# A decoder block with cross gate: vectors loaded as columns, x loaded by tiles on two queues, more dummies in front, and a new order of work

**Profile.** The page is one execution under the profiler, slowest core; times in us unless marked ns, Lnnn a source line. Parts: engine busy times, 40 slices in busy tenths (PEclk is TensorE's granted clock), DMA queues, the critical chain, the costliest instruction groups (busy, mean ns, idle before and its releaser), DMA issues.

```text
span 55.4 us, 1192 instructions; the slowest of 8 cores (53.5 to 55.4 us)
## 1 busy us (share of the span) xinstructions
PE 50.9 (92%) x439; PEld 42.0 (76%) x439; DVE 27.8 (50%) x120; ACT 22.8 (41%) x50; POOL 19.2 (35%) x29
## 2 busy tenths in 40 slices
PE   2997999999999999999999998999999999999900
PEld 1673964999678879876787867898999889998600
DVE  2107542305059949579969989473554303413030
ACT  0090005350383927956630889673044602222000
POOL 4401600000008938989982897600026000000000
PEclk9999999999999999999999999999999999999998
DMA  0497799899998520000000000000000000200002
GB/s 0 113 281 124 231 321 306 269 318 368 291 175 248 186 96 15 0 0 0 0 0 12 0 0 0 0 0 6 12 0 0 0 0 19 76 0 0 0 3 92
DMA packets 3203, 4.93 MB, mean 89 GB/s; under 512 B 375, under 2 KB 1918, under 8 KB 3198
## 3 DMA queue, kind: packets, MB, share of 16 engines
q1 hardware_dynamic: 2960, 4.46, 28.2%
q10 hardware_dynamic: 238, 0.40, 2.2%
HBM read 4.60 MB, written 0.26 MB: 88 GB/s over the span
## 4 chain that ended last, share of the span: by engine, by line
PE 85%; DMA 6%; ACT 1%; ACTq 1%; DVE 1%; issue 1%
PE turn_bank L295 14%; PE score_bank L366 11%; PE score_bank L275 8%; PE av_bank L307 7%; PE score_bank L374 7%; PE turn_bank L224 7%; DMA row<-in_rows 6%; PE turn_bank L374 6%; PE sum_bank L224 3%; PE sum_bank L207 3%; PE sum_bank L319 3%; PE sum_bank L328 3%; PE av_bank L259 3%; PE av_bank L199 2%; PE turn_bank L213 2%; PE score_bank L219 2%
## 5 line engine op out<-in xcount | busy, mean ns | idle before, releaser
L763 POOL TENSOR_TENSOR masked<-masked,top 128x512 f32<-128x512 f32 x12 | 12.4, 1051 | 13.0 <-DVE top L634 13.0
L634 DVE CUSTOM_DVE_ANT_0 masked<-score_bank,mask_bias 128x256 f32<-128x256 f32 x32 | 11.5, 418 | 3.9 <-PE score_bank L275 3.9
L500 ACT ACTIVATE probsT<-turn_bank 128x512 f32<-128x512 f32 x16 | 8.9, 594 | 5.4 <-PE turn_bank L295 5.4
L295 PE MATMUL turn_bank<-ident,masked 128*128 128x128 f32 x64 | 9.1, 278 | 0.2 <-ACT probsT L500 0.2
L295 PEld LDWEIGHTS turn_bank<-ident,masked 128*128 128x128 f32 x64 | 7.1, 141 | 2.4 <-issue 1.0
L366 PEld LDWEIGHTS score_bank<-tT,w 128*128 128x128 f32 x56 | 7.0, 192 | 0.2
L366 PE MATMUL score_bank<-tT,w 128*128 128x128 f32 x56 | 7.1, 275 | 0.0
L514 ACT ACTIVATE hid<-score_bank,col_b 128x128 f32<-128x128 f32 x11 | 3.6, 365 | 8.1 <-PE score_bank L366 8.1
L199 PE MATMUL av_bank<-blank 128*128 128x256 f16 x21 | 5.1, 418 | 1.1 <-DVE blank L582 1.1
L275 PE MATMUL score_bank<-k_all,q_own 32*128 32x256 f32 x64 | 4.8, 400 | 0.0
L199 PEld LDWEIGHTS av_bank<-blank 128*128 128x128 f16 x21 | 2.8, 143 | 2.1 <-DVE blank L582 1.1
(11 more groups left out here) (72 smaller groups left out, 60.1 us busy)
## 6 DMA issues: line engine op xcount, KB each, us to landing
w<-in_W1T SPq DMA_DIRECT2D x1, 1024.0 KB, 10.8
w<-in_W2T SPq DMA_DIRECT2D x1, 1024.0 KB, 15.0
late_rows<-in_rows SPq DMA_DIRECT2D x1, 384.0 KB, 13.0
wk<-in_WkT SPq DMA_DIRECT2D x1, 256.0 KB, 3.4
mask_in<-in_mask SPq DMA_DIRECT2D x1, 256.0 KB, 6.5
wq<-in_WqT ACTq DMA_DIRECT2D x1, 256.0 KB, 6.3
wv<-in_WvT SPq DMA_DIRECT2D x1, 256.0 KB, 6.6
ctx<-in_ctxT SPq DMA_DIRECT2D x1, 256.0 KB, 7.8
```

The lines of the kernel that those rows point to most:

```text
L295: last = pe.transpose(dst[:, j, k, :], masked[:, i % RING, j, k * P:(k + 1) * P], ident[:, :])
L500: act.activation(probsT[:, i % RING, :, :, :], src, ACT.Exp, scale=sign / ROOT).then_inc(exp_done, 1)
L634: dve.tensor_tensor_reduce(masked[:, ring, j, :], halves(score_bank[i % STRIPS])[:, j, :], mask_bias[:, t, :], 1.0, LOWEST, ALU.add, ALU.m ...
L763: pool.tensor_tensor(masked[:, ring, :, :], masked[:, ring, :, :], top[:, ring, :].unsqueeze(2).to_broadcast([P, DUO, S]), ALU.subtract).t ...
```

**Old kernel.**

| what | value |
|---|---|
| time, median of 3 runs | 57.22 us (57.1 to 57.53) |
| profiled execution: time, span of its slowest core | 57.14 us, 55.4 us |
| spans of the 8 cores | 53.5 to 55.4 us |
| PE busy | 50.9 us (92%) |
| DVE, ACT, POOL busy | 27.8 us (50%), 22.8 us (41%), 19.2 us (35%) |
| wk, wq: issue to landing (slowest core) | 3.4 us, 6.3 us |
| granted clock of TensorE, from 5 to 10 us: cores 3, 6, 7 | 1.00, 0.82, 0.71 |

**Task.**

```python
tgt1 = layer_norm(x, g1, be1)
q, k, v = (tgt1 @ W.T + b for W, b in ((Wq, bq), (Wk, bk), (Wv, bv)))   # 16 heads of 16
score = q @ k.T / sqrt(16) + (1 - mask) * -1e9
tgt = x + (softmax(score) @ v) @ Wo.T + bo
tgt = tgt + (memory @ Wg.T + bg)
tgt1 = layer_norm(tgt, g2, be2)
out = tgt + relu(tgt1 @ W1.T + b1) @ W2.T + b2
```

**Patch.** All vectors that are needed by channel (g1, be1, bq, bk, g2, be2, b1) are laid out by the host as columns and come by one load of 128 x 22 numbers, on ScalarE's queue behind the query weight. The value bias comes as a row broadcast to all partitions by a load. `turn_rows`, `spread_bv` and the copies out of PSUM go. Positions and channels are now laid out as consecutive blocks of 128 instead of interleaved, so that x, wq, wk, wv, the mask and the output are read and written in pieces of 1 KB instead of 2 KB. x comes as tile 0 on SyncE's queue and tile 1 on ScalarE's, where before each queue brought half of the partitions. The dummies in front go from 16 to 22, and of the five behind them one stays. wq is second on its queue instead of third; wv and wo go to ScalarE's queue. The orders of all four compute engines are changed from step 7 on.

```diff
-ROW_VECTORS = ("g1", "be1", "bq", "bk", "g2", "be2", "bv", "bo", "bg", "b2")
+COLUMN_VECTORS = ("g1", "be1", "bq", "bk", "g2", "be2", "b1")
+ROW_VECTORS = ("bv", "bo", "bg", "b2")
-WARM_UP = 16
+WARM_UP = 22
-    x_t, mask_t, out_t = (v.rearrange("(p t) d -> p t d", t=NT) for v in (x, mask, out))
+    x_t, mask_t, out_t = (v.rearrange("(t p) d -> p t d", p=P) for v in (x, mask, out))
...
         def _(sp):
-            sp.dma_start(x_in[0:P // 2, :, :], x_t[0:P // 2]).then_inc(x_loaded, 16)
-            sp.dma_start(wk[:, :, :], wkT.rearrange("(p k) n -> p k n", k=NK)).then_inc(wk_loaded, 16)
+            sp.dma_start(x_in[:, 0, :], x_t[:, 0, :]).then_inc(x_loaded, 16)
+            sp.dma_start(wk[:, :, :], wkT.rearrange("(k p) n -> p k n", p=P)).then_inc(wk_loaded, 16)
             sp.dma_start(mask_in[:, :, :], mask_t).then_inc(mask_loaded, 16)
-            sp.dma_start(wv[:, :, :], wvT.rearrange("(p k) n -> p k n", k=NK)).then_inc(wv_loaded, 16)
             sp.dma_start(ctx[:, :, :], ctxT.rearrange("(p k) n -> p k n", k=NK)).then_inc(ctx_loaded, 16)
             sp.dma_start(wg[:, :, :], wgT.rearrange("(p k) n -> p k n", k=NK)).then_inc(wg_loaded, 16)
-            sp.dma_start(wo[:, :, :], woT.rearrange("(k p) n -> p k n", p=P)).then_inc(wo_loaded, 16)
...
-            sp.dma_start(col_b1[:, :], cols).then_inc(b1_loaded, 16)
...
             keep_warm(WARM_UP)
-            turn_rows()
-            keep_warm(3)
             turn_x(0)
-            spread_bv()
+            keep_warm(1)
             turn_x(1)
-            keep_warm(2)
...
             turn_scores(7)
-            gate(1)
+            turn_scores(8)
+            scores(3, 0)
+            scores(3, 1)
             apply_v(1, 0)
             apply_v(1, 1)
-            scores(3, 0)
-            scores(3, 1)
-            turn_scores(8)
-            project_outputs(0, 0)
+            gate(1)
             turn_scores(9)
             turn_scores(10)
+            project_outputs(0, 0)
+            turn_scores(11)
             project_outputs(0, 1)
-            turn_scores(11)
             turn_scores(12)
-            turn_scores(13)
             apply_v(2, 0)
             apply_v(2, 1)
+            turn_scores(13)
+            turn_scores(14)
             turn_normalized(0)
-            turn_scores(14)
             turn_scores(15)
             first_layer(0, 0)
+            first_layer(0, 1)
             apply_v(3, 0)
             apply_v(3, 1)
+            first_layer(0, 2)
...
         def _(act):
-            act.dma_start(x_in[P // 2:P, :, :], x_t[P // 2:P]).then_inc(x_loaded, 16)
-            act.dma_start(row[:, :], rows[0:N_ROWS, :]).then_inc(rows_loaded, 16)
-            act.dma_start(wq[:, :, :], wqT.rearrange("(p k) n -> p k n", k=NK)).then_inc(wq_loaded, 16)
+            act.dma_start(x_in[:, 1, :], x_t[:, 1, :]).then_inc(x_loaded, 16)
+            act.dma_start(wq[:, :, :], wqT.rearrange("(k p) n -> p k n", p=P)).then_inc(wq_loaded, 16)
+            act.dma_start(col[:, :], cols).then_inc(cols_loaded, 16)
+            act.dma_start(wv[:, :, :], wvT.rearrange("(k p) n -> p k n", p=P)).then_inc(wv_loaded, 16)
+            act.dma_start(bv_row[:, :], rows[R_BV:R_BV + 1, :].to_broadcast([P, D])).then_inc(bv_loaded, 16)
+            act.dma_start(wo[:, :, :], woT.rearrange("(k p) n -> p k n", p=P)).then_inc(wo_loaded, 16)
...
             def copy_xt(t):
-                dve.wait_ge(cols_copied, 1)
+                dve.wait_ge(cols_loaded, 16)
                 dve.wait_ge(xt_turned, t + 1)
...
             first_normalize(0)
-            copy_cols()
             first_normalize(1)
...
             maximum(10)
+            maximum(11)
             turn_outputs(0)
             invert_sums(0)
             divide_outputs(0)
+            maximum(12)
+            maximum(13)
+            turn_outputs(1)
             turn_back(0)
-            maximum(11)
-            turn_outputs(1)
             invert_sums(1)
+            maximum(14)
             divide_outputs(1)
-            maximum(12)
             turn_back(1)
-            maximum(13)
-            maximum(14)
+            maximum(15)
             add_residual(0)
             second_norm(0)
-            maximum(15)
```

More of the change, by code:

```diff
@@ L41 @@
 K_PARTS = (0, 1, 0, 1)
-COLUMN_VECTORS = ("b1",)
-ROW_VECTORS = ("g1", "be1", "bq", "bk", "g2", "be2", "bv", "bo", "bg", "b2")
[L47 to L51, removed]
+COLUMN_VECTORS = ("g1", "be1", "bq", "bk", "g2", "be2", "b1")
+C_G1, C_BE1, C_BQ, C_BK, C_G2, C_BE2, C_B1 = range(0, 2 * len(COLUMN_VECTORS), 2)
+N_COLS = C_B1 + NF
+ROW_VECTORS = ("bv", "bo", "bg", "b2")
+R_BV, R_BO, R_BG, R_B2 = range(len(ROW_VECTORS))
 SUB_ON_SCALAR = (2, 6, 10, 14)
-WARM_UP = 16
+WARM_UP = 22
 def build(nc, x, ctxT, mask, wqT, wkT, wvT, woT, wgT, w1T, w2T, cols, rows, eye, select, out):
-    x_t, mask_t, out_t = (v.rearrange("(p t) d -> p t d", t=NT) for v in (x, mask, out))
+    x_t, mask_t, out_t = (v.rearrange("(t p) d -> p t d", p=P) for v in (x, mask, out))
     with ExitStack() as stack:
@@ L75, in build @@
         w1, w2 = sb("w1", [P, NK, FF]), sb("w2", [P, NF, D])
-        row, col, col_b1 = sb("row", [N_ROWS, D]), sb("col", [P, 4 * N_TURNED]), sb("col_b1", [P, NF])
-        bv_row, late_rows = sb("bv_row", [P, D]), sb("late_rows", [P, 3, D])
+        col, bv_row, late_rows = sb("col", [P, N_COLS]), sb("bv_row", [P, D]), sb("late_rows", [P, 3, D])
         ident, zeros = sb("ident", [P, P]), sb("zeros", [P, P])
@@ L86, in build @@
         var1, rstd1 = sb("var1", [P, NT]), sb("rstd1", [P, NT])
-        xhat = sb("xhat", [P, NT, NK, P])
+        xhat = sb("xhat", [P, NT, D])
         xT = sb("xT", [P, NK, S])
@@ L116, in build @@
         xt_bank = [[score_bank[0], score_bank[1]], [score_bank[2], score_bank[3]]]
-        cols_bank, bv_bank = sum_bank, turn_bank[1]
         q_bank, k_bank = turn_bank
@@ L128, in column @@
         def column(c, k):
-            return col[:, c + k * N_TURNED:c + k * N_TURNED + 1]
+            return col[:, c + k:c + k + 1]
         def of_tile(t):
@@ L135, in strip @@
             return slice(r * STRIP, (r + 1) * STRIP)
[L137 to L142, removed]
+        (x_loaded, cols_loaded, bv_loaded, mask_loaded, ctx_loaded, wq_loaded, wk_loaded, wv_loaded, wo_loaded, wg_loaded,
+         w1_loaded, late_rows_loaded, w2_loaded) = (
+            sem(f"{n}_loaded") for n in ("x", "cols", "bv", "mask", "ctx", "wq", "wk", "wv", "wo", "wg", "w1", "late_rows",
+                                         "w2"))
         blank_set, parity_set, bias_q_done = (sem(n) for n in ("blank_set", "parity_set", "bias_q_done"))
@@ L199, in keep_warm @@
                     pe.matmul(av_bank[:, 0:D], blank[:, 0:P], blank[:, :], start=True, stop=True)
[L201 to L214, removed]
             def turn_x(t):
+                if t == 0:
+                    pe.wait_ge(ident_done, 1)
                 pe.wait_ge(xhat_done, t + 1)
                 for k in range(NK):
-                    last = pe.transpose(xt_bank[t][k][:, 0:P], xhat[:, t, k, :], ident[:, :])
+                    last = pe.transpose(xt_bank[t][k][:, 0:P], xhat[:, t, k * P:(k + 1) * P], ident[:, :])
                 last.then_inc(xt_turned, 1)
@@ L236, in first_keys @@
                     pe.wait_ge(wk_loaded, 16)
-                    pe.wait_ge(bv_copied, 1)
                 else:
@@ L245, in other_queries @@
             def other_queries():
-                pe.wait_ge(cols_copied, 1)
                 project(other_q_bank[:, S:S + P], wq, 0, of_tile(1))
@@ L318, in gate @@
                 for k in range(NK):
-                    pe.matmul(halves(sum_bank)[:, t, :], ctx[:, k, :].rearrange("p (n t) -> p t n", t=NT)[:, t, :], wg[:, k, :],
+                    pe.matmul(halves(sum_bank)[:, t, :], ctx[:, k, of_tile(t)], wg[:, k, :],
                               start=t == 0 and k == 0, stop=False, skip_group_check=True)
@@ L410, in _ @@
             turn_scores(7)
-            gate(1)
+            turn_scores(8)
+            scores(3, 0)
+            scores(3, 1)
             apply_v(1, 0)
             apply_v(1, 1)
-            scores(3, 0)
-            scores(3, 1)
-            turn_scores(8)
-            project_outputs(0, 0)
+            gate(1)
             turn_scores(9)
             turn_scores(10)
+            project_outputs(0, 0)
+            turn_scores(11)
             project_outputs(0, 1)
-            turn_scores(11)
             turn_scores(12)
-            turn_scores(13)
             apply_v(2, 0)
             apply_v(2, 1)
+            turn_scores(13)
+            turn_scores(14)
             turn_normalized(0)
-            turn_scores(14)
             turn_scores(15)
             first_layer(0, 0)
+            first_layer(0, 1)
             apply_v(3, 0)
             apply_v(3, 1)
+            first_layer(0, 2)
             second_layer(0, 0)
             project_outputs(1, 0)
-            first_layer(0, 1)
             project_outputs(1, 1)
             second_layer(0, 1)
```

(73 more changed lines are left out.)

**Estimate beforehand.** TensorE was taken to bound the kernel, so an earlier start of the first queries should reach the end: 57.2 - 1.8 (earlier queries) + 0.1 (new order) = 55.5 us, range 54.3 to 56.8 us.

**After the run.** The kernel now needs 2.5% more time.

The changed kernel takes 58.56 us (median of 4 runs, 58.28 to 59.11) against 57.22 us before: the ratio is 1.025, with a 95% interval of 1.014 to 1.035.

The account below looks back on a forecast made before the run.

Parts of the forecast that it names:

- What bounds the kernel: From the first queries TensorE is busy but for one 0.2 us wait, so time saved ahead of them should reach the end.
- What leaves the front: Ahead of the first queries, turned vector rows (1.84 us), spread value bias (1.22 us) and dummies go; queries possible at about 7.7 us.
- When the columns land: Query weight and columns both estimated to land at 7.5 to 8.5 us, so queries start near 8.3 instead of 10.06 us.
- way to the other side: Columns in tiny packets land only at about 10.5 us, TensorE idles, its clock drops: 57.9 us; slower by over 1% given 0.07.
- The clock: TensorE's clock drops after idling for late columns (0.71 granted from 5 to 10 us on a core that waited); not in the sum.
- counter case: The late-column case: landing at about 10.5 us, TensorE idle, clock dropping, 57.9 us in all.
- The new order: In the score stage, small waits on VectorE or ScalarE, taken as 0.1 us of cost.
- The smaller pieces: In the front, the query weight comes in packets of half the size, weighed in the 7.5 to 8.5 us landing estimate.
- The sum: Whole kernel: 57.2 us, less 1.8 for earlier queries, plus 0.1 for the order, gives 55.5 us.

**Why the prediction was wrong.**

The prediction was 55.5 us (54.3 to 56.8), 1.8 us less; the kernel took 58.56 us.

**What bounds the kernel: right.** TensorE is the bound from the first queries to the end, and what the front gains or loses reaches the end. In one execution of the changed kernel the core that got its columns at 7.5 us ended after 52.0 us, and one that got them at 10.2 us after 57.3.

**What leaves the front: right.** The turned rows (1.84 us), the spread value bias (1.22 us) and four dummies are gone. The second transposes of x end at 7.1 us, and queries at about 7.7 us would have been possible, as forecast. (Its own terms for this, the tile at 7.0, 0.4 for transposes and 0.46 for a copy, come to 7.9; the sum did not use them, as the loads were taken to come later.)

**When the columns land: wrong, and the step that failed.** The prediction put query weight and columns at 7.5 to 8.5 us. The weight, issued 1.1 us earlier than before, landed at 6.2 to 8.2 us, so no later than forecast; the columns landed between 7.5 and 10.3 us, on five of eight cores behind 9 us, and the queries of the slowest core started at 10.73 us instead of the forecast 8.3. Eight cores draw at once and the slowest one counts. The estimate named the 128 pieces but gave both loads the same time, so it took 10 KB behind 256 KB for nearly free. Late columns were only its way to the other side, at 10.5 us with 57.9 us in all: that mechanism is what happened, at 10.2 us and 58.56 us, and a slower kernel had a chance of 0.07.

**The main cause** of the slower time is thus the column load: its 128 pieces of 80 bytes run in competition with the large pieces of SyncE's queue and land 7.5 to 10.3 us into the kernel. TensorE waits up to 3.7 us for them, and on the six cores that waited 2.6 us or more it then ran at half speed for some microseconds. Three runs show it. Holding SyncE's later loads back until the columns were there brought them in by 6.0 to 7.5 us, 0.2 us behind the query weight instead of 1.3 to 3.2, and the time to 55.24 us, 3.5% faster than the kernel before on that chip. Leaving the column load out, with all other traffic kept, started the first queries at 7.0 to 7.9 us instead of 8.1 to 10.8. Putting it ahead of the query weight gained nothing (58.82 us): the columns were early, but the weight then landed at 9.5 to 10.7 us. So the load takes 1.3 to 3.2 us from its queue wherever it stands while the other queue is full.

Why few bytes cost so much is argued, not shown: that the small pieces take turns with the large ones of the other queue fits these three runs, but no row shows single turns, and that busy DMA engines delay small pieces in some other way is not ruled out. The Trainium skill, "DMA: Bandwidth & Descriptors", section "Queues, rings and completion order", says that a DMA engine goes round between the queues that have work for it, packet by packet, a packet holding several pieces. By that rule a packet of tiny pieces brings few bytes for its turn. The traces fit it, as the columns took 1.3 to 3.2 us beside a full second queue and 0.2 us beside an empty one; how many pieces go into a turn they do not show.

**The clock: left out of the sum, and one gain not seen.** The prediction gave the lost clock a place only in its counter case. On the slowest core the granted clock was 0.50 from 10 to 16 us, after TensorE had stood still for 3.6 us, and the stretch from the first queries to the first scores took 5.39 us. On the two cores that had waited only 0.9 and 1.8 us it took 2.82 us. With 14 dummies put into the wait it took 2.82 us on seven of the eight cores, on one of them although 2.5 us of idle time were left; the kernel as a whole still took 58.73 to 62.53 us, and in five of the seven runs some cores ran at a mean clock of 0.85 to 0.86, for a cause that stays open. The kernel before needed 3.9 to 5.0 us for the stretch. So the change, had its columns come in time, would have gained 1.7 us here that the prediction's sum did not have (2.82 against 4.56 us on the slowest core, with the other queue held back); with the columns late it lost 0.8 us instead.

The Trainium skill, "TensorE: Matmul & The Clock Gate", Part 1, says that the array falls to 1.2 GHz when idle and reaches 2.4 GHz when kept busy. The traces agree that one level is about half the other: the 14 dummies in the wait took 1.7 us (0.12 us each), where the first 22 took 4.9 us (0.22 us each).

**The new order: right in sign, mis-sized.** The changed order of work in the four compute engines was put at 0.1 us and costs 0.5 us: from the first turned scores to the last result every core took 34.3 us before and 34.8 us after, and with the orders alone put back 34.3 again. TensorE now waits 0.4 to 0.5 us for the second norm.

**The smaller pieces: a doubt that was not needed.** The prediction named pieces of half the size as a reason for late loads. With the layout in pieces of 2 KB put back alone the columns landed at 9 to 10 us as before and the kernel took 58.71 us.

**The sum.** On the slowest core: 0.67 us later to the first queries, 0.83 us for slower projections, 0.14 us in the first scores, 0.47 us for the order, 2.11 us in all; the measured medians differ by 1.34 us, as the landings vary from run to run. Against the forecast of 1.8 us less and 0.1 us for the order, 2.4 us were missed at the start of the queries, 1.0 us in the two stretches at the lower clock and 0.4 us in the order.

**What to carry to other kernels.**

A load is not cheap because it has few bytes. 128 pieces of 80 bytes behind a weight, beside a full second queue, landed 5.8 to 8.6 us after their issue, against 4.3 to 5.8 us with that queue held back. In a start where two queues run full, count the pieces ahead of the first use on both queues, and keep back what is not needed yet: one wait on SyncE turned a kernel 2.5% slower into one 3.5% faster, though one of its six runs took 59.83 us with two cores at a mean clock of 0.85.

Where TensorE must wait early, the wait can be paid again as lost speed: here after 2.6 us and more on six cores, not after 0.9 and 1.8 us on two; but without the column load two cores lost it after waits of 0.5 and 0.9 us. Read matmul durations in the front, not the clock alone; a start that runs at half speed hides a gain.

**What the runs showed that was not expected.**

- A small load ahead of a large one on the same queue delayed the large one (10 KB ahead of 256 KB: from issue to landing the weight took 1.6 to 3.1 us longer, and landed at 9.5 to 10.7 us instead of 6.2 to 8.2).
- The granted clock of a row can read 1.00 while matmuls take twice as long as later. In the kernel before the eight matmuls of the first keys took 1.92 us, in the changed one on core 4 the same eight took 1.06 us, with 1.00 in the row of both. Why the row reads so is not settled.
- With 14 dummies in the wait less than half of it was filled on one core, and that kept the speed: 1.7 us of dummies, then 2.5 us idle, and the clock stayed at 1.00. On another core of the same run, with 2.3 us of waiting left, it fell to 0.50 from 12 to 14 us. Filling part of the wait is no guarantee.
- Holding the mask and what follows it back by 4.3 to 5.8 us cost nothing that reached the end on four cores, the slowest among them, and 0.15 to 0.5 us on the other four.
